# Weight work of an eight-core Perceiver block placed anew: sums, rounding, loads, and filler products on TensorE

## The chip, the cores and the metric

The kernel runs on all eight NeuronCores of one Trainium2 chip. Each core computes 64 of the 512 output tokens (4 batches of 128). Nothing is exchanged between cores; each reads its own inputs and all weights from HBM. The time is that of the slowest core, in microseconds (us), median of the runs.

## The reference, cut to what matters

```python
x = x + cross_attention(layernorm(x), ctx)      # one head of 1024, 2048 keys, softmax
x = x + lightning_attention(layernorm(x))       # 16 heads, rotary, decay mask, RMS norm, Wo
h = silu(bit_linear(layernorm(x), w_gate)) * bit_linear(layernorm(x), w_up)
x = x + bit_linear(rms_norm(h, ln_weight), w_down)

def weight_quant(w):                            # inside bit_linear
    s = 1.0 / clip(mean(abs(w)), 1e-5)
    return clip(round(w * s), -1, 1) / s
def activation_quant(x):                        # per token
    s = 127 / clip(max(abs(x), axis=-1), 1e-5)
    return clip(round(x * s), -128, 127) / s
```

The first attention reads the 2048 context rows as keys and as values; the last 128 of them are replaced by projections of the tokens. The feed-forward matrices are 1024 x 4096 (gate, up) and 4096 x 1024 (down). The absolute mean is over a whole matrix, so no weight of a matrix can be rounded before the last of its units has been loaded and summed.

## The kernel before, in words

**Units.** Feed-forward weights come in 48 units of 128 x 2048 fp32 (1 MB): G0 to G15 (gate), U0 to U15 (up), D0 to D15 (down; units 0 to 47 in the code, `GATE`, `UP`, `DOWN`). Each is loaded raw, summed in absolute value (line 469 on ScalarE, 649 on VectorE), and, once the matrix's mean is known, scaled and rounded to int16 (483 on ScalarE, 684 on VectorE; 481 and 682 for a twin, two D units taken in one instruction) and clamped to -1, 0, 1 on VectorE (691, 686 for a twin). D15 is summed in two halves, one on each engine (645 is VectorE's). The other weights and the context come as units of 128 x 1024 fp32 (0.5 MB) into a ring of slots: `UQ`, `UK`, `UV` (8 each: first attention), `UC` (15 context chunks), and 8 each of the second attention's key, query, value and output weights, called Lk, Lq, Lv and Lo here. TensorE uses each ring unit in `project` (951) or `project_halves` (960).

**Order of the loads.** SyncE issues all of them on one queue, in the order of `dma_order`: ring units in the order of `LOADS`, and before ring unit number n the feed-forward units whose entry in `GATE_BEFORE`, `UP_BEFORE` or `DOWN_BEFORE` is n. A ring unit waits for TensorE's use of the one that held its slot (`unit_used`). An up unit lies where a gate unit was and waits for its clamping (`ternary`), a down unit for that of an up unit; the last ones wait for other points (scores, output of the attention, all ring units used, first gate product). An issue that waits holds up all behind it.

**Order on ScalarE and VectorE.** The work on the activations is written out in order, and at named points between its steps `weights_at(point)` does weight work: `ACT_SUMS`, `DVE_SUMS` say up to which unit sums are taken at a point, `ACT_ROUNDS`, `DVE_TERNS` up to which unit is rounded or clamped. `SUMMED_ON_DVE` and `ROUNDED_ON_DVE` say for each matrix which of its units VectorE takes; the others are ScalarE's. `MEAN_SUM`, `MEAN_MATMUL`, `MEAN_TAKE` say where VectorE totals the sums (660), where TensorE adds over the partitions with a product with `ones` (1043), and where VectorE makes the mean and the scale (665, 667).

**Stages.** Queries, then four blocks b of 512 keys: `scores(b)`, a share of the key or value projection, softmax step by step (`max_done`, `exp_done`), `block_values(b)` with the transposes of the next chunks in between (`transpose_keys`; `take_keys` copies them out on both engines; points `keys{b}{j}`, `max{b}`, `merged{b}`). Then layer norm (point `tokens` on VectorE, `own` on ScalarE), keys, queries and values of the second attention (`krot` after the rotation of the keys), its products (1112, 1123, 1130), and the output projection (960). Then the feed-forward part: `spread(ic)` puts the norm weights of a quarter into a PSUM bank (1146), the quantised tokens are transposed (1161) and copied by ScalarE (595), and for each quarter ic of the hidden row gate and up products (1171) are taken, Silu on ScalarE (606, point `gated{ic}`), `hidden(ic)` on VectorE (894, 897, 899, point `hidden{ic}`), the square sum on ScalarE (612, `squared{ic}`). VectorE quantises the row (920, 922, point `hqb`), and the down products (1205) follow the clamping of the D units one by one.

Of the kernel before, what the change touches and what calls it, by code (L numbers as in the profile page):

```python
# [10 lines left out]
ACT = mybir.ActivationFunctionType  # L11
# [8 lines left out]
P = 128  # L20
# [70 lines left out]
GATE_BEFORE = [3, 11, 12, 15, 16, 19, 21, 21, 23, 23, 24, 26, 28, 28, 28, 29]  # L91
UP_BEFORE = [35, 35, 36, 36, 38, 39, 39, 39, 40, 40, 41, 42, 44, 44, 44, 45]
DOWN_BEFORE = [58, 61, 65, 69, 71, 71, 71, 71, 71, 71, 71, 71, 71, 71, 71, 71]

ACT_SUMS = {'keys00': 4, 'exp1': 5, 'keys12': 10, 'scores2': 16, 'keys21': 18, 'scores3': 23, 'own': 31, 'output': 39, 'gated0': 42, 'squared1': 44, 'squared3': 48}
ACT_ROUNDS = {'exp2': 11, 'keys22': 12, 'keys23': 16, 'own': 32, 'tokens': 36}
DVE_SUMS = {'keys03': 9, 'keys20': 19, 'hqb': 25}
DVE_TERNS = {'max2': 6, 'keys22': 8, 'scores3': 16, 'tokens': 18, 'krot': 32}
MEAN_SUM = {'hqb': 2, 'tokens': 1, 'merged1': 0}
MEAN_TAKE = {'max2': 0, 'tokens': 1, 'hqb': 2}  # L100
MEAN_MATMUL = {'thq': 2, 'weights21': 0, 'k6': 1}
# [4 lines left out]
ROUNDED_ON_DVE = ((0, 2, 7, 10, 11, 14), (0, 1, 6, 8), (0, 2, 3, 6, 10))  # L106
SUMMED_ON_DVE = ((0, 2, 7, 8, 9, 11, 14), (1, 3, 8, 11, 15), (15,))
# [25 lines left out]
def build(nc, x_in, mask, ctx, wx, bqk, bv, wl, wf, lnw_in, rmsw, rot_in, dist_in, ident_in, out):  # L133
    es = ExitStack()
    with es:
# [77 lines left out]
        hqb = at("hqb", 100, [P, IH], BF16)  # L213
# [35 lines left out]
        scalars = small("scalars", [P, 10])  # L249
        mhalf, vpe, ssq, ssum, isx, scg, scu, hsum, hsc, yscale = (scalars[:, n:n + 1] for n in range(10))  # L250
# [7 lines left out]
        def sem(name):  # L258
            return es.enter_context(nc.semaphore(name))
# [15 lines left out]
        consts_made = sem("consts_made")  # L275
        swap_made = sem("swap_made")
# [153 lines left out]
        def _(pool):  # L430
            nc.gpsimd.memset(ones[:], 1.0).then_inc(consts_made, 1)
# [19 lines left out]
        def _(act):  # L451
# [145 lines left out]

            weights_at("tokens")
# [336 lines left out]
        def _(pe):  # L935
# [10 lines left out]

            def project(units, b, chunks, lhs, stop=True):
# [105 lines left out]
            pe.wait_ge(consts_made, 1)  # L1053
# [49 lines left out]
            ins.then_inc(ltq_done, 1)  # L1103
            pe.wait_ge(lkT_act, 1)
# [4 lines left out]
            for hp in range(NH // 2):  # L1109
                for par in range(2):  # L1110
# [3 lines left out]
                    if hp == NH // 2 - 1:  # L1114
                        ins.then_inc(a_done, 1)
            pe.wait_ge(a_evac, 2)
# [9 lines left out]
            ins.then_inc(o_done, 1)  # L1126
            pe.wait_ge(o_act, 1)
# [7 lines left out]
            across(ssq[:], 7, 1, xswap_done)  # L1135
            pe.wait_ge(oT_act, 1)
# [20 lines left out]
            spread(3)  # L1157
            pe.wait_ge(consts_made, 2)
# [125 lines left out]
```

## Time and profile before

| | us |
|---|---|
| three runs | 313.51, 313.53, 315.12 |
| profiled execution, whole | 313.88 |
| its span, slowest core (6) | 312.1 |
| spans of the cores | 305.8 to 312.1 |
| TensorE busy | 231.4 (74%) |
| VectorE busy | 161.7 (52%) |
| ScalarE busy | 162.6 (52%) |
| loaded | 89.4 MB, mean 287 GB/s over the span |

The span is from the first to the last instruction of the slowest core; the whole is the time that is reported. An engine's share of busy time is an average over stages that have different limits. In a row of the timeline, what stands in brackets is the time that the engine was idle before it, and what ended that.

### The profile page before, as it was taken

To read this page: it belongs to the slowest core of one execution; us is meant where nothing else is said; L and a number is where in the kernel's file an instruction comes from. 1 tells how busy PE (TensorE), PEld (TensorE's weight loads), DVE (VectorE), ACT (ScalarE), POOL (GpSimd) and SP (SyncE) were. 2 spreads that over 40 slices of the span, in tenths; PEclk is the share of its full clock that TensorE was granted. 3 is DMA by queue.
4 is the path that set the end of the run, shared out by engine and by line. 5 is a ranking of instruction groups with operands and counts; after the bars stand their busy time and mean duration, and the time that the engine had idled before them with its cause. 6 is when DMAs were issued, how large, how long until landed. Compare 5 with 4: busy or idle time off the path is not lost. (4 is left out here: it accounts for less than half of the span.)

```text
span 312.1 us, 2405 instructions; the slowest of 8 cores (305.8 to 312.1 us)
## 1 busy us (share of the span) xinstructions
PE 231.4 (74%) x842; PEld 107.7 (35%) x842; DVE 161.7 (52%) x210; ACT 162.6 (52%) x181; POOL 4.4 (1%) x16
## 2 busy tenths in 40 slices
PE   0799896997499972989597877867587988923353
PEld 0545433542264331544232423222244333413111
DVE  2202211274414769399754903999812050466993
ACT  1102112500418579777500870999215665999993
POOL 1000000000000000000000000000000010000000
PEclk9999999999769998799959795999885766985598
DMA  7999999999999968999999999999999999990001
GB/s 209 315 328 340 325 331 336 350 316 323 333 340 338 330 173 277 294 336 332 323 337 333 338 345 341 291 295 318 333 232 333 337 350 343 338 352 15 0 0 36
DMA packets 18766, 89.83 MB, mean 288 GB/s; under 512 B 2489, under 2 KB 2745, under 8 KB 12610
## 3 DMA queue, kind: packets, MB, share of 16 engines
q1 hardware_dynamic: 17648, 88.74, 86.4%
q10 hardware_dynamic: 1106, 0.93, 1.1%
q8 instruction: 7, 0.11, 0.1%
q14 instruction: 5, 0.04, 0.0%
HBM read 89.41 MB, written 0.26 MB: 287 GB/s over the span
## 5 line engine op out<-in xcount | busy, mean ns | idle before, releaser
L951 PE MATMUL ps<-ring,xT 128*128 128x512 f32 x160 | 80.5, 654 | 18.3 <-DMA ring<-wl 10.3
L469 ACT ACTIVATE junk<-ffn_raw 128x2048 fp8e4<-128x2048 f32 (+1 forms) x36 | 67.9, 1887 | 15.0 <-DMA ffn_raw<-wf 13.3
L951 PEld LDWEIGHTS ps<-ring,xT 128*128 128x128 f32 x160 | 32.0, 207 | 61.6 <-issue 35.4
L483 ACT ACTIVATE w<-ffn_raw,wscale 128x2048 int16<-128x2048 f32 x24 | 45.9, 1991 | 8.4 <-DVE wscale L667 8.4
L691 DVE TENSOR_SCALAR tern<-w 128x2048 fp8e4<-128x2048 int16 (+1 forms) x38 | 42.3, 1140 | 1.8 <-ACT w L483 0.6
L649 DVE TENSOR_REDUCE absacc<-ffn_raw 128x1 f32<-128x2048 f32 x12 | 27.0, 2280 | 18.7 <-DMA ffn_raw<-wf 18.7
L1035 PE MATMUL ps<-ring,pT 128*128 128x512 f32 x48 | 26.2, 674 | 6.2 <-DVE pT L765 6.2
L996 PE MATMUL ps<-keysT,qT 128*128 128x512 f32 x64 | 28.4, 596 | 2.4 <-issue 1.1
L971 PE MATMUL ps<-ident,ring 128*128 128x128 f32 x120 | 18.5, 305 | 6.7 <-DMA ring<-ctx 5.1
L730 DVE COPY keysT<-ps 128x512 f32<-128x512 f32 x15 | 10.3, 690 | 24.6 <-PE ps L971 24.6
L500 ACT COPY keysT<-ps 128x512 f32<-128x512 f32 x15 | 8.7, 583 | 25.5 <-PE ps L971 25.5
L971 PEld LDWEIGHTS ps<-ident,ring 128*128 128x128 f32 x120 | 15.9, 159 | 14.8 <-issue 8.0
L529 ACT ACTIVATE sc<-sc,negmax 128x512 f32<-128x512 f32 x4 | 2.9, 722 | 31.2 <-DVE negmax L759 31.2
L996 PEld LDWEIGHTS ps<-keysT,qT 128*128 128x128 f32 x64 | 11.9, 190 | 18.1 <-issue 16.9
L684 DVE TENSOR_SCALAR w<-ffn_raw,wscale 128x2048 int16<-128x2048 f32 x14 | 17.9, 1282 | 0.1
L1205 PE MATMUL ps<-tern,hqT 128*64 128x512 bf16 x64 | 10.0, 432 | 10.1 <-DVE tern L686 7.1
L1171 PE MATMUL ps<-tern,xqT 128*64 128x512 fp8e4 x128 | 15.7, 408 | 1.4 <-ACT xqT L595 1.2
L481 ACT ACTIVATE w<-ffn_raw,wscale 128x4096 int16<-128x4096 f32 x4 | 14.6, 3698 | 0.4 <-DVE wscale L667 0.4
L1035 PEld LDWEIGHTS ps<-ring,pT 128*128 128x128 f32 x48 | 9.2, 214 | 13.3 <-issue 6.8
L894 DVE SCALAR_TENSOR_TENSOR hid<-ps,scalars,hid 128x512 f32<-128x512 f32 x4 | 3.0, 749 | 15.8 <-ACT hid L606 15.8
L1171 PEld LDWEIGHTS ps<-tern,xqT 128*64 128x64 bf16 x128 | 7.4, 118 | 9.4 <-issue 1.7
L940 PE MATMUL ps<-ident,stage 128*128 128x128 f32 x16 | 3.0, 351 | 10.1 <-DVE stage L712 10.1
(149 smaller groups left out, 187.7 us busy)
## 6 DMA issues: line engine op xcount, KB each, us to landing
ffn_raw<-wf SPq DMA_DIRECT2D x48, 1024.0 KB, 15.9
ring<-wl SPq DMA_DIRECT2D x32, 512.0 KB, 10.4
ring<-wx SPq DMA_DIRECT2D x24, 512.0 KB, 14.6
ring<-ctx SPq DMA_DIRECT2D x15, 512.0 KB, 9.3
x<-x_in SPq DMA_DIRECT2D x1, 512.0 KB, 4.4
sc<-mask SPq DMA_DIRECT2D x2, 256.0 KB, 12.1
sc<-mask ACTq DMA_DIRECT2D x2, 256.0 KB, 8.2
rot<-rot_in ACTq DMA_DIRECT2D x1, 128.0 KB, 7.1
```

Of the source, the lines that this page charges most:

```text
L469: nc.scalar.activation(junk[:, cols], raw[f][:, cols], ACT.Abs, accum_out=absacc[:, f:f + 1], saturate=False).then_inc(abs_act, 1)
L481: nc.scalar.activation(w162[r], raw2[r][:].rearrange("p (h c) -> p h c", h=4), ACT.Copy, scale=wscale[:, m:m + 1]).then_inc(round_act, 1)
L483: nc.scalar.activation(w16[r], raw[r].rearrange("p (h c) -> p h c", h=2), ACT.Copy, scale=wscale[:, m:m + 1]).then_inc(round_act, 1)
L649: nc.vector.tensor_reduce(absacc[:, f:f + 1], raw[f], AX.X, ALU.add, apply_absolute_value=True).then_inc(abs_dve, 1)
L684: link(nc.vector.tensor_scalar(w16[r], raw[r].rearrange("p (h c) -> p h c", h=2), scale, 1.0, ALU.mult, ALU.min))
L691: nc.vector.tensor_scalar(tern[r][:, :, :], w16[r], -1.0, 1.0, ALU.max, ALU.min, **clamp).then_inc(ternary, 1)
L730: ins = nc.vector.tensor_copy(keysT[:, 4:8, cols], ps[:, b + 1, :].rearrange("p (c t) -> p c t", c=4))
L951: ins = nc.tensor.matmul(ps[:, b + h, :], lhs[:, c, :], ring[SLOT[units[c]]][:, 512 * h:512 * h + 512], start=(c == 0), stop=(stop and c = ...
L971: ins = nc.tensor.transpose(ps[:, b + c // 4, (c % 4) * P:(c % 4 + 1) * P], src[:, c * P:(c + 1) * P], ident[:])
L996: ins = nc.tensor.matmul(ps[:, 6, :], qT[:, c, :], keysT[:, c, :], start=(c == 0), stop=(c == EB - 1))
L1035: ins = nc.tensor.matmul(ps[:, 2 + h, :], pT[:, c, :], ring[SLOT[UC[t]]][:, 512 * h:512 * h + 512], start=(c == 0), stop=(c == BT - 1))
L1171: ins = nc.tensor.matmul(ps[OWN * t:OWN * t + OWN, b, :], xqT[:, c, :], tern[f][:, c % 2, 512 * t:512 * t + 512], start=(c == 0), stop=(c ...
```

## The change

The tables of units are new: where in the order of loads the feed-forward units stand, which units each engine sums and rounds, and at which points. In the third matrix VectorE sums D8, D10 and D12 beside its half of D15, at the points `hidden0`, `hidden1` and `hidden2`; before it summed no whole unit of it. The gate mean's product on TensorE stands one value unit earlier, the up mean's one key unit later. ScalarE takes one Silu of a 128 x 1 column of `ones` ahead of the point `tokens`, into a scratch column. TensorE transposes the quantised tokens before `spread(3)`. `keep_busy(b, n)`, new, takes n products of `ones` with itself into bank b, which nothing reads; it is called with 3 ahead of four waits between the second attention's steps. The memset of `ones` has a semaphore of its own.

```diff
@@ -88,23 +88,23 @@
 UP_ROOMS = [8 * n for n in FREED] + [188, 196, 144, 152]
 DOWN_ROOMS = [UP_ROOMS[n] for n in FREED[:10]] + [176, 128, 136, 144, 152, 0]
 
-GATE_BEFORE = [3, 11, 12, 15, 16, 19, 21, 21, 23, 23, 24, 26, 28, 28, 28, 29]
-UP_BEFORE = [35, 35, 36, 36, 38, 39, 39, 39, 40, 40, 41, 42, 44, 44, 44, 45]
-DOWN_BEFORE = [58, 61, 65, 69, 71, 71, 71, 71, 71, 71, 71, 71, 71, 71, 71, 71]
-
-ACT_SUMS = {'keys00': 4, 'exp1': 5, 'keys12': 10, 'scores2': 16, 'keys21': 18, 'scores3': 23, 'own': 31, 'output': 39, 'gated0': 42, 'squared1': 44, 'squared3': 48}
-ACT_ROUNDS = {'exp2': 11, 'keys22': 12, 'keys23': 16, 'own': 32, 'tokens': 36}
-DVE_SUMS = {'keys03': 9, 'keys20': 19, 'hqb': 25}
-DVE_TERNS = {'max2': 6, 'keys22': 8, 'scores3': 16, 'tokens': 18, 'krot': 32}
+GATE_BEFORE = [3, 9, 14, 15, 16, 18, 19, 20, 23, 23, 23, 25, 27, 28, 28, 28]
+UP_BEFORE = [34, 34, 34, 35, 35, 37, 39, 40, 40, 40, 40, 43, 43, 44, 46, 46]
+DOWN_BEFORE = [59, 62, 63, 67, 71, 71, 71, 71, 71, 71, 71, 71, 71, 71, 71, 71]
+
+ACT_SUMS = {'keys03': 10, 'exp1': 12, 'keys13': 16, 'keys23': 17, 'scores3': 20, 'own': 32, 'output': 38, 'tokens': 41, 'squared3': 48, 'gated0': 42, 'gated3': 44}
+ACT_ROUNDS = {'exp2': 10, 'keys22': 15, 'keys23': 16, 'own': 32}
+DVE_SUMS = {'keys03': 8, 'merged2': 14, 'hidden0': 41, 'hidden1': 43, 'hidden2': 45}
+DVE_TERNS = {'max2': 6, 'keys20': 9, 'keys23': 16, 'krot': 32}
 MEAN_SUM = {'hqb': 2, 'tokens': 1, 'merged1': 0}
 MEAN_TAKE = {'max2': 0, 'tokens': 1, 'hqb': 2}
-MEAN_MATMUL = {'thq': 2, 'weights21': 0, 'k6': 1}
+MEAN_MATMUL = {'thq': 2, 'weights20': 0, 'k7': 1}
 MEAN_BANK = (6, 3, 0)
 MEAN_BLOCK = min(int(point[-2]) for point in MEAN_MATMUL if MEAN_MATMUL[point] == 0)
 
 TWINS = [DOWN + n for n in (0, 4, 7, 11, 13)]
-ROUNDED_ON_DVE = ((0, 2, 7, 10, 11, 14), (0, 1, 6, 8), (0, 2, 3, 6, 10))
-SUMMED_ON_DVE = ((0, 2, 7, 8, 9, 11, 14), (1, 3, 8, 11, 15), (15,))
+ROUNDED_ON_DVE = ((0, 4, 7, 10, 12, 14, 15), (0, 9, 13), (0, 1, 2, 7, 10, 12))
+SUMMED_ON_DVE = ((3, 4, 11, 12), (0, 4, 6, 7, 9, 10, 12), (8, 10, 12, 15))
 
 
 def dma_order():
@@ -246,8 +246,8 @@
         hss = small("hss", [P, IC])
         hmax = small("hmax", [P, IC])
         hst = small("hst", [P, 2])
-        scalars = small("scalars", [P, 10])
-        mhalf, vpe, ssq, ssum, isx, scg, scu, hsum, hsc, yscale = (scalars[:, n:n + 1] for n in range(10))
+        scalars = small("scalars", [P, 11])
+        mhalf, vpe, ssq, ssum, isx, scg, scu, hsum, hsc, yscale, silu1 = (scalars[:, n:n + 1] for n in range(11))
         assert base + at_small[0] <= nc.sbuf_usable_end, (base + at_small[0], nc.sbuf_usable_end)
 
         ps = es.enter_context(nc.psum_tensor("ps", [P, 8, 512], F32))
@@ -273,6 +273,7 @@
         out_landed = sem("out_landed")
 
         consts_made = sem("consts_made")
+        ones_made = sem("ones_made")
         swap_made = sem("swap_made")
         var_ready = sem("var_ready")
         ssq_ready = sem("ssq_ready")
@@ -428,7 +429,7 @@
 
         @block.gpsimd
         def _(pool):
-            nc.gpsimd.memset(ones[:], 1.0).then_inc(consts_made, 1)
+            nc.gpsimd.memset(ones[:], 1.0).then_inc(ones_made, 1)
             nc.gpsimd.memset(mhalf[:], -0.5).then_inc(pchain, 1)
             pool.wait_ge(pchain, 1)
             for n, (v, scale, eps) in enumerate([(mv[:, 1:2], 1.0, 1e-5), (mv[:, 1:2], 1.0, 1e-5),
@@ -595,6 +596,8 @@
             nc.scalar.copy(xqT[:].rearrange("p (h j) t -> p j h t", h=2),
                            ps[:, 2, 0:256].bitcast(BF16).rearrange("p (j h t) -> p j h t", j=4, h=2)).then_inc(xqT_done, 1)
 
+            act.wait_ge(ones_made, 1)
+            nc.scalar.activation(silu1[:], ones[:, 0:1], ACT.Silu)
             weights_at("tokens")
             act.wait_ge(scg_ready, 1)
             def gated(ic):
@@ -944,6 +947,11 @@
                 pe.wait_ge(xT_act, n + 1)
                 pe.wait_ge(xT_dve, n + 1)
 
+            def keep_busy(b, n):
+
+                for _ in range(n):
+                    nc.tensor.matmul(ps[:, b, 0:P], ones[:], ones[:], start=True, stop=True)
+
             def project(units, b, chunks, lhs, stop=True):
                 for c in chunks:
                     wait_unit(pe, units[c])
@@ -1050,7 +1058,7 @@
                         pe.wait_ge(max_done, MEAN_BLOCK + 1)
                     mean_weight(MEAN_MATMUL[point])
 
-            pe.wait_ge(consts_made, 1)
+            pe.wait_ge(ones_made, 1)
             pe.wait_ge(ident_landed, 16)
             transpose_tokens(0)
             transpose_keys(0, 6)
@@ -1101,6 +1109,7 @@
             for j in range(4):
                 ins = nc.tensor.transpose(ps[:, 4, j * P:(j + 1) * P], rot2[:, j * P:(j + 1) * P], ident[:])
             ins.then_inc(ltq_done, 1)
+            keep_busy(5, 3)
             pe.wait_ge(lkT_act, 1)
             pe.wait_ge(lkT_dve, 1)
             pe.wait_ge(lqT_done, 1)
@@ -1113,6 +1122,7 @@
                                            start=True, stop=True)
                     if hp == NH // 2 - 1:
                         ins.then_inc(a_done, 1)
+            keep_busy(4, 3)
             pe.wait_ge(a_evac, 2)
             pe.wait_ge(v_act, 1)
             pe.wait_ge(v_dve, 1)
@@ -1124,6 +1134,7 @@
                                            asb[:, h % 2, (h // 2) * OWN:(h // 2 + 1) * OWN], vtok[:, h * HD:(h + 1) * HD],
                                            start=True, stop=True)
             ins.then_inc(o_done, 1)
+            keep_busy(4, 3)
             pe.wait_ge(o_act, 1)
             pe.wait_ge(o_dve, 1)
             for j in range(4):
@@ -1133,6 +1144,7 @@
             pe.wait_ge(swap_made, 2)
             pe.wait_ge(ssq_ready, 1)
             across(ssq[:], 7, 1, xswap_done)
+            keep_busy(5, 3)
             pe.wait_ge(oT_act, 1)
             pe.wait_ge(oT_dve, 1)
             for c in range(EB):
@@ -1154,12 +1166,12 @@
             pe.wait_ge(xmax_ready, 1)
             across(amax[:, 0:1], 3, 1, xswap_done)
             spread(2)
-            spread(3)
-            pe.wait_ge(consts_made, 2)
+            pe.wait_ge(consts_made, 1)
             pe.wait_ge(xq_done, 1)
             for j in range(4):
                 ins = nc.tensor.transpose(ps[:, 2, :].bitcast(BF16)[:, j * P:(j + 1) * P], xqb[:, j * P:(j + 1) * P], identb[:])
             ins.then_inc(txq_done, 1)
+            spread(3)
             pe.wait_ge(xqT_done, 1)
 
             def hidden_products(first, b, ic, done):
```

## Rows read from the trace of the kernel before

**Rows 1.** The page's slices, 40 of 7.8 us each: DMA share and GB/s.
```profile
DMA  7999999999999968999999999999999999990001
GB/s 209 315 328 340 325 331 336 350 316 323 333 340 338 330 173 277 294 336 332 323 337 333 338 345 341 291 295 318 333 232 333 337 350 343 338 352 15 0 0 36
```

**Rows 2.** The chain that ended last: start us, us, what.
```profile
279.78 2.01 ACT junk L469 x2
...
287.24 0.18 DVE tot L660
...
288.48 7.31 ACT w L481 x2
295.79 1.90 ACT w L483
```

**Rows 3.** Stretches: us, busy us and instructions of each engine, PEclk, DMA share, GB/s.
```profile
80.00:100.00 20.00, 17.36 (x57) 9.78 (x58) 5.31 (x10) 10.07 (x15) 0.00 (x0) 0.74 1.01 337
100.00:120.00 20.00, 15.79 (x46) 7.05 (x44) 15.37 (x16) 14.54 (x15) 0.00 (x0) 1.00 0.81 254
120.00:140.00 20.00, 14.13 (x45) 7.39 (x46) 14.89 (x18) 15.81 (x16) 0.00 (x0) 0.83 0.98 312
...
200.00:220.00 20.00, 14.12 (x45) 5.39 (x42) 19.58 (x18) 20.00 (x25) 0.00 (x0) 1.00 0.97 302
230.00:240.00 10.00, 6.40 (x77) 5.58 (x77) 3.33 (x9) 3.96 (x10) 0.27 (x2) 0.75 0.92 281
...
252.00:262.00 10.00, 8.40 (x26) 3.25 (x26) 2.92 (x11) 5.08 (x7) 0.96 (x2) 0.50 1.00 347
```

**Rows 4.** The same view for core 3 of the same execution.
```profile
200.00:220.00 20.00, 15.35 (x43) 6.19 (x40) 18.86 (x19) 14.61 (x24) 0.00 (x0) 0.98 1.00 326
...
275.00:280.00 5.00, 1.88 (x16) 1.54 (x16) 3.87 (x10) 4.73 (x7) 0.74 (x2) 0.50 0.04 18
```

**Rows 5.** SyncE's issues in order of time: start, us, line, what, how many.
```profile
108.60 6.91 SPq L392 DMA_DIRECT2D ring<-ctx  x3
117.66 2.79 SPq L419 DMA_DIRECT2D ffn_raw<-wf  x2
...
134.60 0.33 SPq L419 DMA_DIRECT2D ffn_raw<-wf  x1
...
228.50 3.00 SPq L392 DMA_DIRECT2D ring<-wl  x4
```

**Rows 6.** TensorE's timeline, the same columns, idle time before in brackets.
```profile
80.20 2.70 PE L951 MATMUL ps<-ring,xT 128*128 128x512 f32 x4 [4.28 <-DMA ring<-wx]
...
110.23 1.98 PE L951 MATMUL ps<-ring,xT 128*128 128x512 f32 x4 [1.67 <-DMA ring<-wx]
...
131.64 1.06 PE L971 MATMUL ps<-ident,ring 128*128 128x128 f32 x8 [0.38 <-DVE keysT L730]
...
224.92 5.26 PE L951 MATMUL ps<-ring,xT 128*128 128x512 f32 x8 [3.17 <-DMA ring<-wl]
```

**Rows 7.** VectorE's timeline: a total, a scale, and the sum of U15.
```profile
111.01 0.17 DVE L660 TENSOR_REDUCE tot<-absacc 128x1 f32<-128x16 f32 x1 [3.48 <-ACT junk L469]
...
113.56 0.16 DVE L667 RECIPROCAL wscale<-wmean 128x1 f32<-128x1 f32 x1
...
188.92 2.29 DVE L649 TENSOR_REDUCE absacc<-ffn_raw 128x1 f32<-128x2048 f32 x1 [8.90 <-DMA ffn_raw<-wf]
```

**Rows 8.** Timelines of ScalarE and VectorE in the feed-forward part.
```profile
256.66 1.91 ACT L469 ACTIVATE junk<-ffn_raw 128x2048 fp8e4<-128x2048 f32 x1 [0.69 <-DMA ffn_raw<-wf]
...
262.68 1.28 ACT L606 ACT_TABLE_LOAD   x1 [3.54 <-PE ps L1171]
...
278.18 0.75 DVE L894 SCALAR_TENSOR_TENSOR hid<-ps,scalars,hid 128x512 f32<-128x512 f32 x1 [2.46 <-ACT hid L606]
...
285.44 1.21 DVE L645 TENSOR_REDUCE absacc<-ffn_raw 128x1 f32<-128x1024 f32 x1
```

**Rows 9.** Who waited for whom, TensorE, 225 to 262 us: us, times, longest.
```profile
PE ps L1130 <- DVE otok L847: 0.6, 1, 0.6
```

## The prediction

> **What bounds the kernel now.** I read the slices of the page first [rows 1]. The DMA row is at nine tenths almost from the start to slice 36 and then near nothing: some 281 us of loading, then 31 us of work on what has landed. The whole of it is one stream of weights, issued by SyncE in a written order, and the GB/s row shows where it is not full: slice 15 (173), slices 26 and 27 (291, 295) and slice 30 (232), against 335 to 350 elsewhere. The table of stretches puts numbers on these [rows 3]: 254 GB/s in 100 to 120 us, 312 in 120 to 140, 302 in 200 to 220, 281 in 230 to 240; a full one shows 337 (80 to 100). The time lost against 337 GB/s is 20 x (1 - 254/337) = 4.9 us, 20 x (1 - 312/337) = 1.5, 20 x (1 - 302/337) = 2.1 and 10 x (1 - 281/337) = 1.7.
>
> The chain that ended last [rows 2] begins after the stream: ScalarE takes the absolute sums of the last units back to back (2.01 us each, from 279.78), after its half of the last one VectorE takes the total at 287.24, the mean follows, and at 288.48 ScalarE starts the rounding of the third matrix, which runs into the end. So two things set the end: when the stream ends, and how long ScalarE and VectorE need from there to the third mean.
>
> A unit of the feed-forward weights is 1.05 MB, at 337 GB/s 3.1 us of stream; a ring unit is half of that, 1.55 us. D6 (the third matrix's unit 6) lands where ScalarE's wait ends, 256.66 [rows 8]; counting 3.04 us a unit at 345 GB/s (slices 31 to 36 have 333 to 352), D8 lands at 262.7, D10 at 268.8, D12 at 274.9, D14 at 281.0, D15 at 284.0.
>
> **The tail, at landings as they are.** ScalarE loses three whole sums of 2.1 us (1.9 and the read-out), VectorE gets three of 2.29 us [rows 7], at hidden0 (D8), hidden1 (D10) and hidden2 (D12). Before, ScalarE was three and a half sums behind when the stream ended; now it takes D13 at about 279.3, D14 at 281.4, half of D15 at 284.0 and is through at 285.3 instead of 287.2. But the mean wants VectorE's half of D15 too (1.21 us at 285.44 [rows 8]), behind the quantising of the hidden row. That follows hidden3, which started at 278.18. In the new order: sum of D12 when it lands (274.9) or when hidden2 is through. hidden2 follows the sum of D10, 270.9 + 2.29 = 273.2, and three operations of 0.75, 0.69 and 0.69 us, 275.4; sum of D12 to 277.7; hidden3 from 277.7, 0.5 us earlier than before. Everything behind it stands as it did, so VectorE's half sum ends near 286.2 and the total is taken at 286.3 against 287.24: **-0.9 us**. The cover is thin: were D12's sum 1 us later, the gain would be gone.
>
> For hidden3 the gate and up products must be there. The transposes of the quantised tokens pass one spread, a 512-column product, 0.99 us at full clock [rows 6] and twice that here, at 0.50 [rows 3]. They and ScalarE's copy (some 0.6 us each) now lie beside the spread, and the copy no longer stands behind the sum at 256.66 (D6 is summed at "tokens" now): the products start about 1.1 us earlier. The Silu table load (1.28 us at 262.68) moves to before the sums of D6 and D7: 1.28 + 0.2 us, then 4.2 us of sums, the first Silu at 262.6 rather than 263.98. ScalarE then has only D9 before the second Silu, where it had three sums. All this feeds hidden3 early and makes VectorE, not ScalarE, the last there. Worth nothing by itself; without it -0.9 would shrink.
>
> The rounding of the third matrix stays six units on VectorE and ten on ScalarE (a twin's second half goes with its first, so 12 and 1 in the list do nothing). ScalarE had four twins (7.31 us for two [rows 2]) and two singles (1.90); it gets three twins and four singles [rows 2]: 3 x 3.65 + 4 x 1.90 = 18.55 against 4 x 3.65 + 2 x 1.90 = 18.4. **+0.2**. VectorE ends well before it as now.
>
> **The stream's first pause (100 to 140 us).** SyncE issued UC12, UC13, UC14 from 108.60 to 115.51, U0 at 117.66 [rows 5]: each ring load waits for TensorE's use of UV0 to UV2, each U for a ternary gate unit. Now: gate units stand ahead of UC6, UC7, UC11, UK7 and UV0, each of which lands 3.1 us later. UK7 was waited for already (4.28 us, until 80.20 [rows 6]); it comes at about 83.3 to 84.4, and TensorE carries 2 to 3 us of delay, and some of it at the half clock, into the scores of block 2. They end at about 109 instead of 106.6. There UV0 is waited for: UV1 lands at 110.2 in both orders (same bytes ahead of it), so UV0 1.55 us before, 108.7. Net: UV0's product 2 to 3 us later, UV1's about 1.3. In exchange G15 lands before UV0, so the total that VectorE took at 111.01, after 3.48 us of waiting for ScalarE's last sum [rows 7], is ready at about 109.7; and the mean's product goes before UV1, when the block's maximum is ready: the scale is there at 112.3 to 112.6 instead of 113.72. U0 follows the scale by the same 4 us (round, two clampings): about 116.4, U1 117.8 (its G2 is now rounded on ScalarE meanwhile), U2 119.8. UC14 goes behind U2: 120 instead of 115.2, which alone would widen the pause by its 1.55 us; the earlier U0 gives back 1.3. It lands at about 130, and its transposes ran at 131.64 [rows 6]: just covered. U4, issued at 134.60 before [rows 5], now gets its ternary at "keys20", about 126, and from 116.4 on nothing in the queue waits with the stream dry. Of the 4.9 us nothing is won, of the 1.5 us in 120 to 140 most: **-1.0**. Bounds: +2 (UC12, UC13 and UC14 all late, none of it made up) and -3 (half of the 6.4 us).
>
> VectorE now sums only G3 and G4 at "keys03", so block 1's maximum no longer waits for two late landings there; ScalarE's sum of G9 then holds the exponential, but G9 lands ahead of G10 and UK7, for which TensorE waits. The seven units U0, 4, 6, 7, 9, 10, 12 are summed on VectorE at "tokens", 7 x 2.29 = 16 us, in a stretch in which it idled 8.90 us for U15's landing at 188.92 after 3 sums [rows 7]: four more are 9.1 us, over as U15 lands, whose sum (2.29) goes to ScalarE. Nothing.
>
> **The stream's second and third pause (200 to 240 us).** Here the new order puts Lv3 ahead of D0, Lv6 ahead of D1, D3 ahead of Lo4, and D2 ahead of Lo0. Lv6 was waited for (3.2 us, until 224.92 [rows 6]); the slots that Lo2 and Lo3 need were free at 228.50 and later [rows 5], and the dip of 281 GB/s follows it. With Lv6 3.1 us earlier Lo2's slot is free some 3 us earlier. VectorE rotates the keys at once after the scale (two ternary units, 5 us, stood ahead), which lets the transposed keys go earlier; all sixteen up units then go behind the rotation, ScalarE rounds 13 instead of 12 (+1.9 us) and has nothing of the chain to do before the transposed queries come. The mean's product goes behind the last key unit instead of the one before; since U14 and U15 now go before that unit, the scale comes at about the same time, 194 to 195. Bounds of what this brings: 0, and 2.1 + 1.7 + 0.5 (180 to 200) = 4.3 us. Core 3, in the same execution, has 326 GB/s in 200 to 220 [rows 4], so the order does not force the dip, and the slowest core's dips are in part its own luck. I take a bit over the half: **-2.5**.
>
> **The fillers.** Four groups of three 128-column products. The two 512-column products of a unit take 1.98 us at full clock [rows 6], so 128 columns take 0.25 and three 0.75; at half clock 1.5. They lie in waits of which the shortest is 0.6 us [rows 9]. Cost 0.2 us there, up to some 3 us in all four if the clock is low in each and the other waits no longer. Granted clock: 0.50 in 252 to 262 us, 0.75 in 230 to 240 [rows 3]. If they keep the upper level (2.4 GHz) there, the products gain about 1.5 us (they start some 3 us before 262 and run at half rate until then), but VectorE's sums set hidden3. Between +3 and -1.5 I take 0, since the output projection's last two units come late.
> The Trainium skill ("TensorE: Matmul & The Clock Gate", HAM oscillation — how this bites in real kernels) says that idle gaps, not total work, send the clock to its lower level. By that rule the fillers are worth the second end, and the sum would be up to 1.5 us lower.
>
> **Sum.** -0.9 + 0.2 - 1.0 - 2.5 + 0 = -4.2. The profiled execution took 313.88 (span 312.1, 1.8 around it), the median of three is 313.53: 309.7 and **309.3**.
>
> **Rivals.** *Only the tail.* The stream's rate is shared with the other cores, and the total cannot go faster: what is filled here is missing there; no core would end its stream earlier. For it: core 3 has no dip in 200 to 220 and 18 GB/s after 275 [rows 4]: its share came earlier, not more often. Then -0.7 and perhaps -0.3: 312.6. The Trainium skill ("DMA: Bandwidth & Descriptors", Where 436 GB/s comes from) sets about 358 GB/s as the share of a core when both of an HBM domain stream; rates of 345 here come near it. By that rule this rival is what happens, save for the first pause, which all cores share.
>
> *The stream runs full to the end.* All of 200 to 240 (4.3), 2 of the first pause, 0.7 of the tail: 306.5. For it: enough is issued ahead. Against: UC12 and UC13 still wait for TensorE.
>
> *Slower: the late keys.* UK7, UC7 and UC11 3.1 us later each; if TensorE comes out of block 1 at half clock for longer (0.74 in 80 to 100 [rows 3]), the scores of block 2 end past 110, the point from which UV0 covers nothing. UC12, the scale and with it U0 slip by as much, and UC14, behind U2, lands after its transposes want it: pause +2.5, and nothing is won later, since all releases hang on TensorE. 313.5 + 2.5 - 0.7 = 315.3.
>
> **Chances.** Forecast 0.50, only the tail 0.20, full stream 0.17, late keys 0.13. A measurement tells 0.5% (312.0 to 315.1) from no change. Faster: the forecast's nearly whole, the full stream and a quarter of the tail: 0.72. Same 0.16, slower 0.12. Range 304.8 to 313.3: it holds forecast, full stream and the tail rival, and leaves out the slower case and the forecast's far ends.
>
> **What the profile after would show.** Right: the DMA row ends about 3.5 us earlier; in 120 to 140 and 200 to 240 us above 325 GB/s; wscale near 112.5; in the tail total taken by VectorE with no wait for ScalarE, released by its own half sum; the table load outside the wait for the first gate product. Wrong: the stream ends at 281 again, or hidden3 waits behind the sum of D12, or the chain is ScalarE's sums still.

## The result: faster by 0.7%, half of what was forecast

The changed kernel took 311.75 us (median of 20 runs) against 314.17 for the kernel before in the same series; the ratio is 0.9930, 95% interval 0.9912 to 0.9949. On the 313.53 us of the prediction that is 311.3, -2.2 us, where -4.2 was forecast (309.3). Once more in a later group the change gave 0.9939 (0.9912 to 0.9966). Its profiled execution took 313.3 us, above its median; its slowest core is now core 7, with a span of 311.5.

The page of the kernel after, slices as in [rows 1] (TensorE's granted clock first):

```profile
span 311.5 us, 2450 instructions; the slowest of 8 cores (304.1 to 311.5 us)
...
PEclk9999999799989998699959797899599978975577
DMA  6999999999999957999999999989999999990001
GB/s 175 299 322 343 331 335 333 340 318 325 347 314 337 329 175 219 284 327 326 357 335 343 338 338 318 327 314 296 346 340 315 348 348 342 326 368 21 0 2 34
```

The stream still ends in slice 36. The pause in slices 15 and 16 is there as before (175, 219; before 173, 277). What has gone is the 232 of slice 30. In its place this core has less in the first two slices (175, 299; before 209, 315) and in slice 16. The same stretches as in [rows 3], core 7 of the kernel after (columns as there):

```profile
core 7: us, PE busy (x) PEld busy (x) DVE busy (x) ACT busy (x) POOL busy (x), PEclk, DMA share, GB/s
100.00:120.00 20.00, 17.57 (x51) 8.00 (x50) 13.64 (x16) 13.30 (x14) 0.00 (x0) 1.00 0.72 238
120.00:140.00 20.00, 12.03 (x40) 6.24 (x40) 14.11 (x18) 13.68 (x14) 0.00 (x0) 0.83 0.98 297
200.00:220.00 20.00, 13.89 (x49) 4.68 (x45) 18.86 (x17) 20.00 (x12) 0.00 (x0) 0.96 0.94 309
230.00:240.00 10.00, 9.09 (x105) 7.06 (x105) 2.99 (x9) 5.26 (x12) 0.74 (x2) 1.00 1.00 329
```

Three of the four were to be above 325 GB/s by the prediction's last paragraph; only 230 to 240 is. And that one shows nothing about the order, as the other cores of the kernel before tell (230 to 240 us of cores 0, 5 and 7):

```profile
core 0: us, PE busy (x) PEld busy (x) DVE busy (x) ACT busy (x) POOL busy (x), PEclk, DMA share, GB/s
230.00:240.00 10.00, 7.70 (x54) 4.44 (x56) 2.27 (x8) 6.87 (x12) 0.74 (x2) 0.66 1.00 334
core 5: us, PE busy (x) PEld busy (x) DVE busy (x) ACT busy (x) POOL busy (x), PEclk, DMA share, GB/s
230.00:240.00 10.00, 7.27 (x74) 5.38 (x74) 2.63 (x8) 4.63 (x10) 0.74 (x2) 0.63 1.00 332
core 7: us, PE busy (x) PEld busy (x) DVE busy (x) ACT busy (x) POOL busy (x), PEclk, DMA share, GB/s
230.00:240.00 10.00, 7.70 (x54) 4.45 (x56) 2.30 (x8) 6.92 (x12) 0.74 (x2) 0.66 1.01 358
```

Seven of the eight cores had 329 to 358 GB/s there; the 281 of core 6 was that core's in that execution. In 200 to 220 us the median of the eight was 319 before and 311 after.

The tail of the kernel after, ScalarE and VectorE of core 7 in the order of the engines (start, us, line, operation, idle before); the rows before are in [rows 2, 8]:

```profile
255.82 1.28 ACT L600 ACT_TABLE_LOAD   x1
...
261.21 0.67 ACT L609 ACTIVATE hid<-ps,scalars 128x512 f32<-128x512 f32 x1
...
278.04 0.63 ACT L615 ACTIVATE junk<-hid 128x512 fp8e4<-128x512 f32 x1 [3.15 <-DVE hid L897]
...
283.41 1.06 ACT L470 ACTIVATE junk<-ffn_raw 128x1024 fp8e4<-128x1024 f32 x1 [0.44 <-DMA ffn_raw<-wf]
...
275.06 2.29 DVE L652 TENSOR_REDUCE absacc<-ffn_raw 128x1 f32<-128x2048 f32 x1
277.26 0.74 DVE L897 SCALAR_TENSOR_TENSOR hid<-ps,scalars,hid 128x512 f32<-128x512 f32 x1
...
284.51 1.21 DVE L648 TENSOR_REDUCE absacc<-ffn_raw 128x1 f32<-128x1024 f32 x1
285.82 0.17 DVE L663 TENSOR_REDUCE tot<-absacc 128x1 f32<-128x17 f32 x1
```

This part came as the prediction has it: ScalarE waits for D15 and is through with it at 284.6, VectorE sums D12 from 275.06 (forecast 275.4), starts hidden3 at 277.26 (forecast 277.7, before 278.18), its own half of D15 is last, and the total is at 285.82 (forecast 286.3, before 287.24).

Since one core of one execution misleads, I took from the traces, for each of the eight cores, when D15's load completes (its completions on the semaphore, as the trace records them), how long it is from there to the third matrix's total on VectorE and to the end of the span, and the medians over the cores (the kernels of the runs are described below; "short tail" is the change's tail with D12 on ScalarE). The profile of the tail alone fell into a slower state of the chip and is left out:

```
kernel                                   D15 landed   total from there  end from there  span
before                                   280.1        3.41              28.3            308.4
after                                    279.7        2.15              27.3            307.5
after, once more (e13)                   278.9        2.24              27.4            305.9
front alone (e2)                         279.1        4.05              28.9            308.0
sums of the tail alone (e5)              277.7        2.72              27.6            305.3
Silu and transposes alone (e6)           278.6        2.54              27.5            306.0
after without fillers (e3)               278.4        2.39              27.5            305.3
after, D12 on ScalarE (e4)               278.9        1.35              27.0            306.3
the same, nine more fillers (e8)         277.8        1.35              26.4            304.4
after, UC14 back (e9)                    278.1        2.10              27.2            305.2
D12 on ScalarE, UC14 back (e10)          278.5        1.35              26.4            304.9
the same, mean behind UV1 (e14)          279.0        1.35              26.5            305.4
short tail, old front, no fillers (e11)  278.4        1.35              26.5            305.3
short tail, old front, fillers (e15)     278.5        1.35              26.5            304.9
short tail, new front, no fillers (e16)  277.8        1.35              26.5            304.5
after with old gate order (e12)          280.9        1.99              27.3            308.3
```

The last column adds up only within rounding and medians. A stream's end differs by 2.4 us between executions of kernels with the same order of loads (277.7 to 280.1 for the old order); the part behind it, where the tail is the same, by some tenths.

### The profile page after: what moved, and what is told of

Read it like the earlier page. It is cut to its first block, busy times and chain, and to the rows that moved or that the text cites. A ratio compares the mean times of both kernels' runs of the same rounds, so it can differ in the third digit from the quotient of the medians.

```text
span 311.5 us, 2450 instructions; the slowest of 8 cores (304.1 to 311.5 us)
## 1 busy us (share of the span) xinstructions
PE 232.4 (75%) x866; PEld 107.8 (35%) x866; DVE 165.6 (53%) x211; ACT 159.5 (51%) x179; POOL 4.4 (1%) x16
## 4 chain that ended last, share of the span: by engine, by line
DMA 53%; PE 22%; DVE 9%; ACT 8%; issue 3%; SPq 2%; POOL 1%; POOLq 0%; DVEq 0%
DMA ring<-wl 16%; DMA ffn_raw<-wf 15%; DMA ring<-wx 12%; PE ps L959 11%; DMA ring<-ctx 9%; ACT w L484 4%; ACT w L482 3%; PE ps L1025 3%; DMA x<-x_in 2%; PE ps L979 2%; DVE tern L694 2%; DVE w L687 2%; PE ps L968 1%; SPq L420 1%; PE ps L1016 1%
## 5 line engine op out<-in xcount | busy, mean ns | idle before, releaser
L470 ACT ACTIVATE junk<-ffn_raw 128x2048 fp8e4<-128x2048 f32 (+1 forms) x34 | 64.1, 1885 | 25.8 <-DMA ffn_raw<-wf 24.2
L484 ACT ACTIVATE w<-ffn_raw,wscale 128x2048 int16<-128x2048 f32 x26 | 49.8, 1989 | 5.2 <-DVE wscale L670 5.2
L652 DVE TENSOR_REDUCE absacc<-ffn_raw 128x1 f32<-128x2048 f32 x14 | 31.2, 2278 | 0.1
L1004 PE MATMUL ps<-keysT,qT 128*128 128x512 f32 x64 | 28.3, 595 | 1.6 <-DVE keysT L733 0.9
L733 DVE COPY keysT<-ps 128x512 f32<-128x512 f32 x15 | 10.4, 691 | 28.3 <-PE ps L979 28.1
L979 PE MATMUL ps<-ident,ring 128*128 128x128 f32 x120 | 17.8, 296 | 9.8 <-DMA ring<-ctx 9.0
L979 PEld LDWEIGHTS ps<-ident,ring 128*128 128x128 f32 x120 | 14.6, 152 | 18.2 <-DMA ring<-ctx 14.5
L1217 PE MATMUL ps<-tern,hqT 128*64 128x512 bf16 x64 | 13.3, 575 | 7.6 <-DVE tern L689 6.9
L687 DVE TENSOR_SCALAR w<-ffn_raw,wscale 128x2048 int16<-128x2048 f32 x12 | 15.4, 1280 | 0.0
L482 ACT ACTIVATE w<-ffn_raw,wscale 128x4096 int16<-128x4096 f32 x3 | 11.0, 3694 | 0.0
L1217 PEld LDWEIGHTS ps<-tern,hqT 128*64 128x64 bf16 x64 | 4.3, 148 | 16.1 <-issue 7.5
```

Of the source, the lines that this page charges most:

```text
L470: nc.scalar.activation(junk[:, cols], raw[f][:, cols], ACT.Abs, accum_out=absacc[:, f:f + 1], saturate=False).then_inc(abs_act, 1)
L482: nc.scalar.activation(w162[r], raw2[r][:].rearrange("p (h c) -> p h c", h=4), ACT.Copy, scale=wscale[:, m:m + 1]).then_inc(round_act, 1)
L484: nc.scalar.activation(w16[r], raw[r].rearrange("p (h c) -> p h c", h=2), ACT.Copy, scale=wscale[:, m:m + 1]).then_inc(round_act, 1)
L652: nc.vector.tensor_reduce(absacc[:, f:f + 1], raw[f], AX.X, ALU.add, apply_absolute_value=True).then_inc(abs_dve, 1)
L687: link(nc.vector.tensor_scalar(w16[r], raw[r].rearrange("p (h c) -> p h c", h=2), scale, 1.0, ALU.mult, ALU.min))
L979: ins = nc.tensor.transpose(ps[:, b + c // 4, (c % 4) * P:(c % 4 + 1) * P], src[:, c * P:(c + 1) * P], ident[:])
```

## The experiments

Theory T: the gain is made behind the stream, and the order of loads does not move the stream's end. Rival S: the order does. Theory F: the fillers do, through the clock. All runs are against the kernel before on the same chip, five rounds each.

**Tail alone.** The kernel before with the tail's part of the change:

```diff
-..., 'output': 39, 'gated0': 42, 'squared1': 44, 'squared3': 48}
+..., 'output': 38, 'tokens': 41, 'gated0': 42, 'gated3': 44, 'squared3': 48}
+DVE_SUMS = {..., 'hidden0': 41, 'hidden1': 43, 'hidden2': 45}
-SUMMED_ON_DVE = (..., (15,))            ROUNDED_ON_DVE = (..., (0, 2, 3, 6, 10))
+SUMMED_ON_DVE = (..., (8, 10, 12, 15))  ROUNDED_ON_DVE = (..., (0, 1, 2, 7, 10, 12))
+            nc.scalar.activation(silu1[:], ones[:, 0:1], ACT.Silu)
+            (token transposes ahead of spread(3))
```

> Kernel before with only the tail's part of the change: VectorE sums D8, D10 and D12 and the sums on ScalarE placed for it, the third matrix's rounding split as in the change, Silu table load and token transposes early; loads, gate and up tables as before, no fillers. Theory T (the gain is made behind the stream, whose end the order of loads does not move): -1.0 to -1.6 us against before, ratio 0.995 to 0.997. Rival S (the new order of loads makes at least half of the gain): -0.8 us at most, 0.9975 or more, and the rest shows in the front kernel. Theory F (the fillers make the rest through the clock): as T, and the kernel without fillers is 0.7 us or more slower than the change.

Measured: 0.9962 (0.9934 to 0.9990), -1.2 us. As T has it; but the interval reaches into what S allows (0.9975 or more), and it is the next run that parts them.

**Front alone.** The kernel before with the change's `GATE_BEFORE`, `UP_BEFORE`, `DOWN_BEFORE`, the gate and up parts of the other tables, and the two means' places; nothing of the tail, no fillers.

> Kernel before with only the front's part: order of loads, sums, rounding, means of gate and up as in the change; the third matrix's sums and rounding, Silu, transposes as before, no fillers. T: within 0.5 us of before (0.9985 to 1.0015), the last transfer lands as late, seen over the eight cores. S: -1.2 us or more, 0.996 or less, the stream ends earlier by as much. F: as T.

Measured: 0.9998 (0.9964 to 1.0031). The stream's end is at 279.1, within what executions of the old order show. S (0.996 or less) falls: the interval leaves 1.1 us of gain at most, so the term of -3.5 us is not there. The part behind the landing is 28.9 us here, 0.6 more than in the kernel before, and could hide as much of a gain in front; the landings of all runs, below, do not show one.

**The change without fillers.** The four calls of `keep_busy` gone.

> The change without its four groups of fillers. T and S: the same time as the change (0.993), since the output projection waits for its last units. F: 0.7 us or more slower than the change, ratio 0.9955 or more; granted clock in 230 to 240 us back to 0.6 to 0.8 from 1.00.

Measured: 0.9938 (0.9908 to 0.9968), as the change. The clock does what F says; core 0, first without the fillers, then with them:

```profile
230.00:240.00 10.00, 8.69 (x56) 4.70 (x56) 1.34 (x6) 7.82 (x13) 0.74 (x2) 0.61 1.00 334
```

```profile
230.00:240.00 10.00, 9.07 (x48) 3.81 (x50) 1.34 (x6) 9.54 (x14) 0.74 (x2) 1.00 1.02 347
```

0.61 against 1.00 of the upper level, and the time is the same. In the kernel after the output projection runs at 1.08 us a unit and then waits for each of its last four:

```profile
237.18 0.91 PE L953 MATMUL ps<-ones 128*128 128x128 f32 x6
238.02 3.65 PE L968 MATMUL ps<-ring,oT 128*64 128x512 f32 x16
242.54 1.08 PE L968 MATMUL ps<-ring,oT 128*64 128x512 f32 x4 [0.87 <-DMA ring<-wl]
244.20 1.08 PE L968 MATMUL ps<-ring,oT 128*64 128x512 f32 x4 [0.58 <-DMA ring<-wl]
245.44 1.08 PE L968 MATMUL ps<-ring,oT 128*64 128x512 f32 x4 [0.17 <-DMA ring<-wl]
246.70 1.08 PE L968 MATMUL ps<-ring,oT 128*64 128x512 f32 x4 [0.18 <-DMA ring<-wl]
```

**D12 on ScalarE.** VectorE's sum ahead of hidden3 was the longest thing on the way to the third mean, while ScalarE idled 3.15 us for it.

```diff
-ACT_SUMS = {..., 'gated3': 44, 'squared3': 48}
+ACT_SUMS = {..., 'gated3': 44, 'squared2': 45, 'squared3': 48}
-DVE_SUMS = {..., 'hidden0': 41, 'hidden1': 43, 'hidden2': 45}
+DVE_SUMS = {..., 'hidden0': 41, 'hidden1': 43}
-SUMMED_ON_DVE = (..., (8, 10, 12, 15))
+SUMMED_ON_DVE = (..., (8, 10, 15))
```

> The change with D12 summed on ScalarE after the square sum of quarter 2, where ScalarE idled 3.15 us for hidden3, instead of on VectorE ahead of hidden3. T (what bounds the third mean is VectorE: D12's sum, then hidden3, the quantising, its half of D15): hidden3 starts 2.2 us earlier, VectorE's half sum then waits for D15's landing, total 1.0 us earlier, the time 1.0 us under the change (0.990). Rival (ScalarE bounds it again): ScalarE is 2.1 us later through D13, D14 and its half of D15, no gain or slower, 0.993 to 0.996.

Measured: 0.9894 (0.9851 to 0.9938). Core 1, its slowest, ScalarE's and VectorE's half of D15 and the total:

```profile
281.02 1.06 ACT L470 ACTIVATE junk<-ffn_raw 128x1024 fp8e4<-128x1024 f32 x1 [0.51 <-DMA ffn_raw<-wf]
...
281.02 1.22 DVE L648 TENSOR_REDUCE absacc<-ffn_raw 128x1 f32<-128x1024 f32 x1 [0.79 <-DMA ffn_raw<-wf]
282.35 0.17 DVE L663 TENSOR_REDUCE tot<-absacc 128x1 f32<-128x17 f32 x1
```

Both engines now wait for the landing, and the total follows it by 1.33 us. In the change it followed ScalarE's wait for D15 (283.41) by 2.41; in the kernel before it came 2.9 to 4.1 us behind the landing. Five of the eight cores here have the total 1.35 us behind the landing, the floor of that step. In cores 2 and 3 it is 2.7 and 3.4, and ScalarE begins its half of D15 0.7 and 1.4 us late, as the rival had it; the median is at the floor. The rest of the tail is the rounding.

**The tail's sums alone.** As the first, but rounding, Silu load and transposes as before.

> Kernel before with the third matrix's sums alone placed as in the change (VectorE D8, D10, D12), its rounding, Silu load and transposes as before, no fillers. T: the sums are the whole of the tail's gain: as the tail kernel (0.996), or 0.2 us better for the rounding left alone. Rival (the early Silu load and transposes are needed for it, since hidden3 hangs on the products): within 0.5 us of before, 0.998 to 1.001.

Measured: 0.9945 (0.9912 to 0.9979). As T has it, and the rival falls.

**Silu load and transposes alone.** The one Silu of a column and the transposes ahead of `spread(3)`, nothing else.

> Kernel before with the Silu table load and the token transposes early, and nothing else. T: hidden up to 0.5 us (0.9985 to 1.000), since ScalarE's sums set the third mean: its work ends at the same time. Rival: ScalarE gains the 1.28 us of the load, which it now spends ahead of the gate product: 0.996 to 0.997.

Measured: 0.9952 (0.9925 to 0.9979): the rival, not my theory. Core 3, its slowest, ScalarE's first Silu and VectorE's total:

```profile
259.13 0.69 ACT L609 ACTIVATE hid<-ps,scalars 128x512 f32<-128x512 f32 x1 [2.26 <-PE ps L1179]
...
282.42 0.17 DVE L663 TENSOR_REDUCE tot<-absacc 128x1 f32<-128x17 f32 x1 [0.60 <-ACT junk L470]
```

From the start of the first Silu to the total it is 23.29 us. In the kernel before it was 263.98 to 287.24, 23.26, and on its eight cores 23.25 to 23.29, with 0.28 us of waits in it on each: the same piece of ScalarE's work. So in the kernel before this piece set the third mean, and its start did, not D15's landing. What the first Silu starts earlier, against the landing, the total comes earlier: as the median of the cores it is 2.54 us behind the landing instead of 3.41. Two cores of this run are at the floor already (1.35 and 1.38). That the load of 1.28 us [rows 8] and the transposes share this 0.9 us, and how, is not shown.

**Nine more fillers** behind the third mean's product, on top of D12 on ScalarE:

```diff
             mean_at("thq")
+            keep_busy(5, 9)
             pe.wait_ge(hqT_act, 1)
```

> The kernel with D12 on ScalarE, and nine more filler products on TensorE behind the third mean's product, in its wait of 5 us for the first clamped unit. F: the down products run at the upper level (granted clock in 284 to 306 us 0.9 or more in all cores, 0.65 to 0.85 now), the last unit's four products and their wait 0.5 us shorter: 0.988. T: the clock falls again between the units; within 0.2 us of the kernel without them (0.9894).

Measured: 0.9911 (0.9876 to 0.9945), against 0.9894 without them: no difference that can be told. The mean granted clock of 284 to 306 us goes to 0.73 to 0.98 in the eight cores (0.65 to 0.85 without), so three reach the 0.9 that F names, and three are no higher than without (cores 0, 1 and 6). F's condition is not met in all. T's 0.2 us of the kernel without them is not met either, but the two are from different groups, and their intervals overlap.

**UC14 back ahead of the first up units** in the change: `UP_BEFORE = [35, 35, 35, 35, 35, 37, ...]`.

> The change with the context chunk UC14 put back ahead of the first three up units (in the change it waits behind U2's release). T: the first pause is 1.5 us shorter in 110 to 120 us, but the stream's end moves by less than 0.5 us, and the time stays (0.991 to 0.995). S: -1 us or more against the change (0.990 or less).

Measured: 0.9909 (0.9880 to 0.9939). At the edge between both. As the median of the cores the rate in 100 to 120 us is 275 GB/s against 261 in the change; D15 lands at 278.1, within what other kernels with the new order show.

**Both**, D12 on ScalarE and UC14 back.

> The change with D12 on ScalarE and UC14 back ahead of the first three up units. T: no worse than D12 alone (0.9894), at most 0.2% better: 0.987 to 0.990; the total is taken 1.3 us after D15 lands. S: the two gains add, 0.986 or less, with the stream's end 1 us or more earlier than in the control.

Measured: 308.34 us, 0.9860 (0.9818 to 0.9902). It is the best ratio of all, and by its interval faster than the change (0.9912 to 0.9949) too. Of its profile the stream's end (278.5 as the median of the cores) is no earlier than the control's 278.9, so S's reason for it is not shown.

**Short tail, old front, no fillers.** The kernel before with the whole of the tail's part, and with D12 on ScalarE.

> Kernel before with the whole of the tail's part and D12 on ScalarE; order of loads, gate and up tables as before, no fillers. T: all the gain is in the tail, so it equals the change with D12 on ScalarE: 0.988 to 0.991. S: the new front is worth something once the tail no longer hides it: 0.993 or more.

Measured: 0.9931 (0.9893 to 0.9969). It lies on S's side of the line, 0.4% above the same tail with the new front, and the two intervals overlap. Two more runs cross front and fillers, and settle it below.

**Gate order undone.** The change with the old `GATE_BEFORE`.

> The change with the gate units back in their old places in the order of loads (key and context units UC6, UC7, UC11, UK7 and UV0 no longer behind one more gate unit each). If their delay costs the first pause its gain: scores of block 2 end 2 us earlier, 0.5 us or more better than the control (0.991 or less). T: the same as the control within 0.3 us; the pause only shifts.

Measured: 0.9987 (0.9964 to 1.0011), 0.5% slower than its control, and neither expectation. The median rate in 100 to 120 us falls to 235 GB/s (control 256), D15 lands at 280.9 (control 278.9), the part behind is equal. TensorE of core 0:

```profile
104.53 1.96 PE L959 MATMUL ps<-ring,xT 128*128 128x512 f32 x4 [0.62 <-DMA ring<-wx]
111.43 0.59 PE L1051 MATMUL ps<-tot,ones 128*128 128x1 f32 x2 [4.95 <-DVE negmax L762]
111.88 6.79 PE L959 MATMUL ps<-ring,xT 128*128 128x512 f32 x12
```

UV0 is used at once, and then TensorE stands 4.95 us for the block's maximum, because the gate mean's product stands ahead of UV1 in the new tables; UV1's slot comes free late, and the queue stands behind it:

```profile
106.51 9.09 SPq L393 DMA_DIRECT2D ring<-ctx  x2
116.75 3.10 SPq L420 DMA_DIRECT2D ffn_raw<-wf  x3
119.90 0.71 SPq L393 DMA_DIRECT2D ring<-ctx  x1
```

UC12 goes at 106.51 and UC13 not before 115.3. All eight cores have this wait, 1.7 to 5.0 us; UC13 goes at 115.1 as their median, 113.5 in the control. In the change the product's wait is 0.66 us instead of 4.95 (0.7 at most in any core), since UV0 itself comes late. So the new places hold together, and one of them taken back costs. That the product's wait makes the 0.5% is read from the trace; no run has the old gate order with the product behind UV1.

**The control**, the change once more.

> The change itself once more, as the control of this group on the same chip: 0.991 to 0.995.

Measured: 0.9939 (0.9912 to 0.9966).

**The gate mean's product behind UV1 again**, on top of the best kernel: `MEAN_MATMUL = {'thq': 2, 'weights21': 0, 'k7': 1}`.

> The kernel with D12 on ScalarE and UC14 moved back, with the gate mean's product on TensorE behind UV1 again. If its place ahead of UV1 keeps the first pause open (TensorE waits there for the block's maximum, so UV1's slot and UC13 come late): UC13 issued 1 us or more earlier, more than 262 GB/s in 100 to 120 us as the median of the cores, 0.2% or more under its own control (0.986). If not: 0.985 to 0.990.

Measured: 0.9952 (0.9922 to 0.9982), with 248 GB/s as the median of 100 to 120 us, no better than 258 in the kernel it was made from. UC13 goes 0.8 us earlier (112.5 against 113.3 as the median), but the scale and with it U0 come 1.4 us later (117.4 against 116.0). Its place ahead of UV1 does not keep the pause open. But this kernel differs from the 0.9860 by that place alone, and its stream ends 0.5 us later, so 0.9% has no mechanism that I can show: part of the 0.9860 is likely the luck of its six runs.

**Short tail crossed.** Old front with fillers, and new front without.

> Short tail (D12 on ScalarE), order of loads and front tables as before, fillers as in the change. If the fillers make the difference of 0.4% to the change with D12 on ScalarE: 0.990 or less. If the order does: 0.992 or more.

Measured: 0.9943 (0.9913 to 0.9974).

> Short tail, order of loads and front tables of the change, no fillers. If the order makes the difference: 0.990 or less. If the fillers do: 0.992 or more. If neither, e15 and e16 lie within 0.3% of each other and of both earlier ones.

Measured: 0.9942 (0.9909 to 0.9975). The two are equal and equal to the old front without fillers (0.9931). Neither the front nor the fillers explains the 0.9894 and the 0.9860; what they have over these three is within the intervals. Their parts behind D15's landing are all 26.5 us, 1.8 less than before, 0.6% of the time: for these three the tail is the whole of the gain. These three, 0.9931 to 0.9943, are at the level of the change's two measurements (0.9930, 0.9939) although their part behind the landing is 0.8 to 0.9 us shorter; the end of the stream, which differs by more than that, hides it.

## Why the prediction missed

**The stream, -3.5 us of the -4.2: the step that failed.** The prediction took the dips of the slowest core's GB/s for pauses of the order. Front alone is 0.9998, and the ends of the stream over the cores are the same for both orders: 277.7 to 280.1 for the old (five executions, median 278.5), 277.8 to 279.7 for the new (ten, with the runs that move UC14 or the mean's product; median 278.7).

The term that measured nothing is the second and third pause (-2.5). As the median of the cores 200 to 220 us has 319 GB/s before and 311 after, 230 to 240 us 333 and 332; rows of two or three other cores, as above, would have shown seven of eight at 329 to 358 GB/s. I had core 3's 326 in [rows 4], read it as "the order does not force the dip", and then still counted half of it as gain.

The first pause (-1.0) is real, all cores have it in both kernels (100 to 120 us, median 269 GB/s before, 261 after), and the new order moves its parts as forecast. Core 7 alone hides that: its first loads had landed 1.8 us later than core 6's in the kernel before. As medians of the eight cores VectorE waits 2.5 us for ScalarE's last gate sum instead of 4.3, the scale is there at 111.6 instead of 113.7 (forecast 112.3 to 112.6), and U0 is issued at 116.0 instead of 117.6 (forecast 116.4). Over the runs these medians of the scale are 112.0 to 113.7 with the old order and 110.3 to 111.8 with the new, mean's product ahead of UV1. But UC12 goes at 110.8 instead of 107.8, UC13 at 113.3 instead of 112.3, and UC14, behind U2, at 119.2 instead of 115.2. The prediction had these delays too and still counted a surplus in 120 to 140 us; there the median is 319 GB/s, 318 before.

An order can cost, though. With the gate order undone 100 to 120 us falls to 235 GB/s and the stream ends at 280.9, the latest of all. What is shown is that this new order as a whole ends the stream no earlier than the old one, not that no order could.

**The rival "only the tail"** describes what happened in the front. Over longer stretches without waits the cores of the kernel before have 328 to 345 GB/s (140 to 180 and 250 to 275 us, cores 0, 1, 3 and 5). The Trainium skill ("DMA: Bandwidth & Descriptors", Where 436 GB/s comes from) sets about 358 GB/s as a core's share. The traces agree in that nothing above it lasts: the highest in the rows of core 7 of the kernel after are 388 over 5 us (275 to 280 us) and 368 over one slice. That one core's dip is another's gain, as the rival has it, no run shows. Its number, 312.6, was 1.3 us too high, for the next reason.

**The tail, -0.7: right in its course, a little too small.** In the two slowest cores, whose D15 landed at the same time (283.4), the total was forecast at 286.3 and came at 285.82, before 287.24. As medians of the cores it is 2.15 us behind the landing instead of 3.41, 1.26 gained where 0.9 was forecast. The rounding's +0.2 is as forecast: 287.06 to 305.55 for 18.49 us, before 18.3. Together the part behind D15's landing fell by 1.0 (28.3 to 27.3; 27.4 in the control).

What failed here is the sentence "worth nothing by itself" for the Silu load and the transposes: alone they give -1.5 us (0.9952), the sums alone -1.7 (0.9945), both with the new rounding -1.2 (0.9962), and these three do not differ beyond their intervals. They are two ways to shorten the same wait of the total, ScalarE's 23.26 us from the first Silu on, and when one is done VectorE's chain and the landing leave little to the other (2.54 and 2.72 us behind the landing singly, 2.15 in the change). The prediction took ScalarE for three and a half sums behind at the end of the stream; in core 6 D15 landed at 283.37, and ScalarE began its half of it 2.7 us later, VectorE 2.1. It looked at the end of the chain of waits [rows 2], and not at how far back ScalarE's work was without a gap.

**The rest of the 2.2 us.** -1.0 is seen behind the landing. About 1 us more is in the measured ratio (0.6 at the near end of its interval) and in no stretch that I can name; D15's landing differs by 2 us between executions, and in the profile of the kernel before it was a late one. This stays open, as does whether the new front is worth something up to 0.4%, the end of its interval. That the sum of -4.2 came within a factor of two of the measured -2.2 says nothing for its largest term.

**The fillers, 0: right.** They cost 0.83 to 0.94 us a group at full clock, a little over the 0.75 priced. The granted clock in 230 to 240 us is 1.00 in all eight cores against 0.57 to 1.00 before, and the second end of that term, up to 1.5 us, is not in the time. The Trainium skill ("TensorE: Matmul & The Clock Gate", HAM oscillation — how this bites in real kernels) has it that idle gaps send the clock down. The trace agrees in this stretch, where the fillers fill gaps and the clock stays up.

**The slower rival** did not come. Its mechanism is half visible: UK7 was used at 84.93, not 80.20, and UV0 was waited for 1.71 us all the same, so the cover held in this core. That giving the gate units their old places back makes the kernel slower (0.9987) was in no forecast.

## What to carry to other kernels

When a stream's rate dips, look at the same stretch in all cores before calling it a pause: what only one core shows is not forced by the order of the loads, which all cores have. It holds the other way too: one core's times against another's hid here that the scale and U0 had come earlier. When several engines wait for the end of a stream, follow each engine's work back from the end until its first real wait: if it has none for 23 us, the start of that piece sets the end, and what shortens it and what brings it forward do not simply add. And where tables of places have been set together, undoing one of them tells about the set, not about the one.

## What the runs showed of the hardware that I had not expected

With the four groups of fillers the granted clock in 230 to 240 us was 1.00 in all eight cores, where it had been 0.57 to 0.75 in six of them (in the control six had 0.98 or more and two 0.81); in 252 to 262 us, where there are none, it was 0.65 to 0.97 in the kernel after and 0.50 to 0.77 before, so it did not stay up in most cores. And the table load costs ScalarE its 1.28 us and nothing more: the Silu of one column starts 1.29 us after the load does, and the next sum 0.11 us behind that.
